# Layer norms behind cross attention and self-attention taken into those stages

## The chip, the cores and the metric

The kernel runs on one core of a Trainium2 chip, as one launch. The time is the device time of the whole program in microseconds (us). Lower is better.

## The reference

A two-layer Perceiver-like network over 32 batches of 64 tokens with 256 features (2048 tokens, in 16 tiles of 128 tokens, two batches in a tile). Each sublayer adds to X what it computes from the normalised X:

```
x = x + L0_xattn(layernorm(x), ctx)                 # softmax(x ctx^T) ctx
x = x + L0_attn(layernorm(x), ...)                  # gated delta net
x = x + L0_ffn(layernorm(x), ...)                   # mixture of 8 experts
x = x + L1_xattn(layernorm(x), ctx, ctx, bias, ...) # 16 heads of 16, bias and padding mask
x = x + L1_attn(layernorm(x), Q, K, V, O)           # 16 heads of 64, causal
x = x + L1_ffn(layernorm(x), gate, up, down)        # quantised gated network

layernorm(x) = (x - mean(x)) / sqrt(var(x) + 1e-5)  # over the 256 features, no gain
```

The change concerns the two norms behind L1_xattn and L1_attn.

## The kernel before, in words

X stays in SBUF as `X[128, 16, 256]`. The stages are functions, each with its own buffers, semaphores and instruction block. At its end every stage clears its semaphores and all engines meet at a barrier (`free_semaphores`, L64 and around), so no stage overlaps the next. The order of work on an engine is the order in which the code issues it; only semaphores tie the engines.

`stage_ln` (L66 to L93) computes the statistics of all tiles: on VectorE 16 `bn_stats` (in a hardware loop, L83), 16 `bn_aggr` into `mean_rstd` (L86), then Sqrt of the variance plus eps on ScalarE (L93) and a reciprocal on VectorE (L88). It stood behind the delta net, behind cross attention ("ln4") and behind the weight transposes for the last network ("ln5"). The first stage and the expert stage already compute the norm behind them in their own block.

`stage_feature_major` follows a norm: for each tile VectorE normalises (L1557), TensorE transposes (L1547), ScalarE copies into `xnT` (L1568), with two buffers.

`stage_cross_attention` works on half-tiles n = 0 to 31, two for a tile t, unrolled. VectorE has for each n: logits of n+1 (L1873), two copies of transposed probabilities pT (`keep`, L1880), and by turns the scaling (L1895, L1901) or, in odd n, the update of X of tile t-1 (L1909), which is followed by `keep(n, 3)`. TensorE: transposes (L1675), values (L1689), scales (L1707), projection (L1697), scores (L1665). Exponentials and the other copies are on ScalarE, masks and the output bias on GpSimd. The stage ends with `scaled(15)` and `update(15)`.

`stage_self_attention` works on units u of two tiles; TensorE projects q, k and v of unit u+1 while unit u is attended. Units 0 to 5 run in a hardware loop of two units, units 6 and 7 are unrolled. VectorE stages the input of the next unit (`stage_x`, xu, L2147) at the start of a unit, copies every second projection (L2097, L2100), does the softmax's sums (L2157 to L2171), half of zT (L2189) and the update of X (L2194). In the unrolled units, jobs that quantise the weights of the last network (L2245 to L2252) are mixed in.

`stage_ffn_weights` transposes these weights (L2276 on TensorE, L2288 and L2291 on ScalarE); VectorE has nothing to do in it.

The very first stage has, for its own norm, this order of waits on ScalarE:

```
act.wait_ge(m["eps_ready"], 1)                    # L206
for c, (lo, hi) in enumerate(WHOLE):
    act.wait_ge(m["var_ready"], hi)               # L208
    nc.scalar.activation(mr[:, lo:hi, 1], ..., ACT.Sqrt, bias=eps[:])   # L209
```

Of the kernel before, what the change touches and what calls it, by code (L numbers as in the profile page):

```python
# [7 lines left out]
ACT = mybir.ActivationFunctionType  # L8
# [7 lines left out]
P = 128  # L16
B, S, D = 32, 64, 256
S2 = 256
NT = B * S // P
DC = D // P  # L20
H = 16
LN_EPS = 1e-5
# [1545 lines left out]
                    nc.scalar.copy(xnT[:, :, bass.ds(i * P, P)], ps[:, p, 0:DC * P].rearrange("p (c t) -> p c t", c=DC)).then_inc(used, 1)  # L1568


def stage_cross_attention(nc, X, xnT, consts, a, kT_scr, v_scr):

    with ExitStack() as ctx:
        s = Scope(nc, ctx, "ca")
# [28 lines left out]
        rb = s.sb("rb", [P, 2 * DC, S])  # L1603
        oe = s.sb("oe", [P, 2, 2 * DC, S])
        oT = s.sb("oT", [P, DC, 2, S])
        ps = s.ps("ps", [P, 8, 512])
        VALUE, SIDE = 6, 7
        names = ("w_in wo_in q_made q_ready qm_ready bvb_ready bvo_made bo_ready bo_added pad_ready amb_ready s_made lg_ready exp_ready "
                 "pT_madeA pT_madeD pT_keptA pT_keptD pv_made rinv_ready rT_made rT_ready rw_ready r_made r_ready oe_ready oT_ready wo_made x_ready").split()
        m = {n: s.sem(n) for n in names}  # L1610
        kT_in, v_in, pm_in = ([s.sem(f"{n}{p}") for p in range(2)] for n in ("kT_in", "v_in", "pm_in"))
        block = ctx.enter_context(nc.Block())
# [139 lines left out]
        @block.scalar  # L1752
        def _(act):
            def exponentials(n, j0, j1):
                if n >= 2:
                    act.wait_ge(m["pT_madeD"], n * 2 - 2)
                if n >= 4:
                    act.wait_ge(m["rinv_ready"], n // 2 - 1)
                for j in range(j0, j1):
                    act.wait_ge(m["lg_ready"], n * PAIRS + j + 1)  # L1760
                    nc.scalar.activation(prob[:, n % 2, j], lg[:, n % 2, j], ACT.Exp, bias=mn[:, n % 2, j:j + 1],  # L1761
                                         scale=-1.0, accum_out=sums[:, n // 2 % 2, n % 2, j:j + 1]).then_inc(m["exp_ready"], 1)

            def keep(n, k):
                if n >= 2:
                    act.wait_ge(m["pv_made"], n - 1)
                act.wait_ge(m["pT_madeA"], n * 2 + k // 2 + 1)
                nc.scalar.copy(pT[:, n % 2, 2 * k:2 * k + 2], ps[:, 4, :]).then_inc(m["pT_keptA"], 1)  # L1768

            def turned(t):  # L1770
                act.wait_ge(m["rT_made"], t + 1)
                if t:
                    act.wait_ge(m["rw_ready"], t)
                nc.scalar.copy(rT[:], ps[0:2 * PAIRS, SIDE, D:D + P]).then_inc(m["rT_ready"], 1)

            def scales(t):
                act.wait_ge(m["r_made"], t + 1)
                act.wait_ge(m["q_made"], min(t + 4, NT))
                if t:
                    act.wait_ge(m["oe_ready"], t)  # L1780
                nc.scalar.copy(rb[:].rearrange("p x s -> p (x s)"), ps[:, SIDE, 0:D]).then_inc(m["r_ready"], 1)

            exponentials(0, 0, PAIRS)
            for n in range(NP):
                t, p = divmod(n, 2)
                more = n + 1 < NP
                if more:
                    exponentials(n + 1, 0, 4)
                keep(n, 0)
                if p:  # L1790
                    turned(t)
                elif t:
                    scales(t - 1)
                if more:
                    exponentials(n + 1, 4, 6)
                keep(n, 2)
                if more:
                    exponentials(n + 1, 6, 8)
            scales(NT - 1)

        @block.gpsimd
        def _(pool):
# [48 lines left out]

        @block.vector
        def _(dve):
            dve.wait_ge(m["w_in"], 64)

            def queries(t, b):
# [47 lines left out]
            def update(t):  # L1904
                dve.wait_ge(m["bo_added"], t + 1)
                dve.wait_ge(m["wo_made"], t + 1)
                if t + 2 <= NT:
                    dve.wait_ge(m["rT_ready"], t + 2)
                nc.vector.tensor_tensor(X[:, t, :], ps[:, SIDE, 0:D], X[:, t, :], ALU.add).then_inc(m["x_ready"], 1)  # L1909

            queries(0, 4)
            queries(1, 5)
# [5 lines left out]
            for n in range(NP):  # L1918
                t, p = divmod(n, 2)
# [17 lines left out]
                keep(n, 3)  # L1937
            scaled(NT - 1)
            update(NT - 1)


def stage_self_attention(nc, X, xnT, consts, a, w_ffn):

# [1 line left out]
    with ExitStack() as ctx:  # L1947
        s = Scope(nc, ctx, "sa")
# [14 lines left out]
        lg = s.sb("lg", [P, H, S])  # L1963
        prob = s.sb("prob", [P, H, S])
        mx = s.sb("mx", [P, H])
        pT = s.sb("pT", [P, HC, P])
        zT = s.sb("zT", [P, HC, P])
        ps = s.ps("ps", [P, 8, 512])
        names = ("w_in dve_step spacer xu_ready projA_made projA_used projD_made projD_used s_made s_used max_sub exp_ready prob_ready "
                 "pT_made pT_ready z_made zA_ready zD_ready o_made o_used v_ready").split()  # L1970
        m = {n: s.sem(n) for n in names}
        w_scale = s.sb("w_scale", [P, FFN_COLS // FFN_BLK])
        w_inv = s.sb("w_inv", [P, FFN_COLS // FFN_BLK])
# [130 lines left out]
        @block.scalar  # L2104
        def _(act):
            act.sem_inc(m["projA_used"], 1)
            act.sem_inc(m["zA_ready"], 1)

            def exponentials(i):
                act.wait_ge(m["max_sub"], i + 1)  # L2110
                nc.scalar.activation(prob[:], lg[:], ACT.Exp).then_inc(m["exp_ready"], 1)

            def attend(u, p, more):
                for t in range(2):
                    i = u * 2 + t

                    def fill(n):
                        if more:
                            leave(act, nc.scalar.copy, u + 1, 1 - p, FILL[t][n], FILL[t][n + 1], 0)

                    fill(0)
                    act.wait_ge(m["pT_made"], i + 1)
                    nc.scalar.copy(pT[:], ps[:, 4:6, :]).then_inc(m["pT_ready"], 1)
                    fill(1)
                    act.wait_ge(m["z_made"], i + 1)
                    nc.scalar.copy(zT[0:S], ps[0:S, 2:4, :]).then_inc(m["zA_ready"], 1)
                    if t == 0 or more:
                        exponentials(i + 1)
                    fill(2)

            leave(act, nc.scalar.copy, 0, 0, 0, NCH, 0)
            exponentials(0)
            with act.Fori(0, NU // 2 - 1) as g:
                attend(g * 2, 0, True)
                attend(g * 2 + 1, 1, True)
            attend(NU - 2, 0, True)
            attend(NU - 1, 1, False)

        @block.vector
        def _(dve):  # L2140
            dve.sem_inc(m["projD_used"], 1)
            dve.sem_inc(m["zD_ready"], 1)
            dve.sem_inc(m["o_used"], 1)
# [7 lines left out]
            def next_job(unrolled):  # L2151
                if unrolled and jobs:
                    jobs.pop(0)()
# [19 lines left out]
            def attend(u, p, more, unrolled=False):  # L2173
                for t in range(2):
                    i = u * 2 + t

                    def fill(n):
                        if more:
                            leave(dve, nc.vector.tensor_copy, u + 1, 1 - p, FILL[t][n], FILL[t][n + 1], 1)

                    if more and t == 0:
                        stage_x(u + 1, 1 - p)
                    fill(0)
                    next_job(unrolled)
                    fill(1)
                    if t == 0 or more:
                        less_maxima(i + 1)
                    dve.wait_ge(m["z_made"], i + 1)
                    nc.vector.tensor_copy(zT[S:P], ps[S:P, 2:4, :]).then_inc(m["zD_ready"], 1)  # L2189
                    fill(2)  # L2190
                    if t == 0 or more:
                        normalise(i + 1)
                    dve.wait_ge(m["o_made"], i + 1)
                    nc.vector.tensor_tensor(X[:, i, :], ps[:, 4, 0:D], X[:, i, :], ALU.add).then_inc(m["o_used"], 1)  # L2194
                    next_job(unrolled)

            stage_x(0, 0)
# [7 lines left out]
            attend(NU - 2, 0, True, unrolled=True)  # L2205
            attend(NU - 1, 1, False, unrolled=True)
            assert not jobs


FFN_BLK = 32  # L2210
# [287 lines left out]
def build_program(nc, a, out):  # L2498

    with ExitStack() as ctx:  # L2500
        s = Scope(nc, ctx, "main")
        X = s.sb("x", [P, NT, D])
# [19 lines left out]
            stage_moe_experts(nc, X, mean_rstd, consts, a, xn_scr, out_scr, idx_tab, gate_tab, early)  # L2522
        xnT = s.sb("xnT", [P, DC, B * S])
        stage_feature_major(nc, X, mean_rstd, consts, xnT, "fm3")
        stage_cross_attention(nc, X, xnT, consts, a, kT_scr, v_scr)
        stage_ln(nc, X, mean_rstd, "ln4")
        stage_feature_major(nc, X, mean_rstd, consts, xnT, "fm4")
        w_ffn = s.sb("w_ffn", [P, FFN_COLS])
        stage_self_attention(nc, X, xnT, consts, a, w_ffn)
        wT = s.sb("ffn_wT", [P, DC, 12 * P])  # L2530
        wdT = s.sb("ffn_wdT", [P, 2, 6, P])
        stage_ffn_weights(nc, consts, w_ffn, wT, wdT)
        stage_ln(nc, X, mean_rstd, "ln5")
        stage_feature_major(nc, X, mean_rstd, consts, xnT, "fm5")
        stage_ffn(nc, X, xnT, consts, wT, wdT, out)

# [107 lines left out]
```

## Time and profile before

| | |
|---|---|
| runs shown, median (lowest to highest), us | 1978.06 (1973.38 to 1980.46) |
| profiled execution, us | 1974.85 |
| its span, us | 1973.0 |
| mean granted TensorE clock | 0.826 |
| busy, share of the span | PE 74%, PEld 52%, DVE 54%, ACT 32%, POOL 20% |
| cross attention | about 1066 to 1286 us |
| self-attention | about 1308 to 1668 us |

PE is TensorE's multiplying, PEld its loading of weights, DVE VectorE, ACT ScalarE, POOL GpSimd, SP SyncE (it issues most DMAs). The page cuts the span into 40 slices of some 49 us and gives the busy share in tenths:

```profile
PE   5668988988649443899994999947899986594027
DVE  4458569296570447111113888734554565545971
ACT  2252443434302110112112888712222222235340
```

Slices 23 to 26 are cross attention, 27 to 34 self-attention. A time in a row is counted from the span's start.

### The profile page before, as it was taken

What the parts mean: (1) busy time and instruction counts of PE and PEld (TensorE: products, weight loads), DVE (VectorE), ACT (ScalarE), POOL (GpSimd) and SP (SyncE); (2) the same over time, 40 slices, a digit from 0 to 9 for tenths busy, and PEclk for the clock granted to TensorE, in tenths of its full rate; (3) what the DMA queues carried; (4) which work ended last, traced back from release to release, by engine and by line L of the source; (5) the groups of instructions that cost most, each with busy time, mean ns of one, the idle gap of its engine ahead of it and who ended that gap; (6) DMA issues with size and microseconds to landing.
All of it is one profiled execution on the core that took longest, in us unless ns stands there. A gap on an engine that the chain in (4) does not pass through costs nothing. (4 is left out here: it accounts for less than half of the span.)

```text
span 1973.0 us, 33765 instructions
## 1 busy us (share of the span) xinstructions
PE 1468.8 (74%) x12983; PEld 1016.4 (52%) x12983; DVE 1059.1 (54%) x2288; ACT 640.0 (32%) x1316; POOL 397.4 (20%) x522
## 2 busy tenths in 40 slices
PE   5668988988649443899994999947899986594027
PEld 2345856757427333566662777626667765241003
DVE  4458569296570447111113888734554565545971
ACT  2252443434302110112112888712222222235340
POOL 0025217053040002233422455400000000002400
PEclk9879688697667555899995999958999999697559
DMA  8404222123202040134413233230111000000001
GB/s 307 159 0 107 67 44 97 34 54 119 44 15 94 31 149 11 49 98 131 132 18 100 85 90 92 69 133 22 23 40 24 21 22 22 1 0 0 0 0 43
DMA packets 126885, 125.60 MB, mean 64 GB/s; under 512 B 46225, under 2 KB 108065, under 8 KB 125730
## 3 DMA queue, kind: packets, MB, share of 16 engines
q1 hardware_dynamic: 100194, 91.28, 15.7%
q10 hardware_dynamic: 20416, 24.12, 3.6%
q0 software_dynamic: 6144, 8.39, 2.3%
q8 instruction: 89, 1.46, 0.3%
q14 instruction: 42, 0.34, 0.1%
HBM read 83.92 MB, written 31.46 MB: 58 GB/s over the span
## 5 line engine op out<-in xcount | busy, mean ns | idle before, releaser
L2412 POOL TENSOR_SCALAR ff_u<-ff_u 128x2048 f32<-128x2048 f32 x6 | 34.5, 5749 | 553.9 <-ACT ff_u L2385 553.9
L1761 ACT ACTIVATE ca_prob<-ca_lg,ca_mn 128x256 f32<-128x256 f32 x256 | 127.4, 500 | 27.6 <-DVE ca_mn L1873 26.8
L1448 PE MATMUL ex_ps_h<-ex_xiT,moe_w 128*128 128x512 f32 x256 | 113.7, 603 | 1.3 <-DVE ex_xiT L1492 1.3
L1459 PE MATMUL ex_ps_y<-moe_w,ex_hT 128*128 128x256 f32 x512 | 112.4, 380 | 0.9 <-ACT ex_hT L1480 0.9
L1459 PEld LDWEIGHTS ex_ps_y<-moe_w,ex_hT 128*128 128x128 f32 x512 | 96.6, 190 | 15.9 <-issue 2.9
L1480 ACT ACTIVATE ex_hT<-ex_ps_h,moe_b 128x512 f32<-128x512 f32 x64 | 44.0, 687 | 175.7 <-PE ex_ps_h L1448 175.7
L1873 DVE CUSTOM_DVE_ANT_0 ca_lg<-ca_ps,ca_amb 128x256 f32<-128x256 f32 x256 | 93.0, 415 | 8.8 <-PE ca_ps L1665 8.0
L2349 PE MATMUL ff_ps<-main_xnT,main_ffn_wT 128*128 x192 | 84.3, 602 | 6.1 <-DVE main_xnT L2449 6.1
L2339 PE MATMUL ff_ps<-main_consts,ff_col 128*1 128x128 f32 x5 | 1.8, 352 | 115.1 <-DVE ff_col L2425 115.1
L2016 PE MATMUL sa_ps<-sa_xu,sa_wq 128*128 128x256 f32 x256 | 63.9, 406 | 29.8 <-DVE sa_xu L2147 14.8
L1422 POOL DMA_INDIRECT moe_out_scr<-ex_yg,moe_idx_tab x32 | 50.4, 1575 | 162.3 <-DVE ex_yg L1510 157.4
L1675 PE MATMUL ca_ps<-main_consts,ca_prob 128*128 128x128 f32 x512 | 73.1, 282 | 12.2 <-DVE ca_pT L1880 6.6
L1448 PEld LDWEIGHTS ex_ps_h<-ex_xiT,moe_w 128*128 128x128 f32 x256 | 49.5, 194 | 61.0 <-issue 58.9
L642 PE MATMUL dn_ps<-dn_wv,dn_ctxT 128*128 128x256 f32 x256 | 61.0, 394 | 26.4 <-DVE main_x L1031 26.4
L1675 PEld LDWEIGHTS ca_ps<-main_consts,ca_prob 128*128 128x128 f32 x512 | 56.1, 142 | 34.3 <-ACT ca_pT L1768 17.2
L642 PEld LDWEIGHTS dn_ps<-dn_wv,dn_ctxT 128*128 128x128 f32 x256 | 50.6, 198 | 41.5 <-issue 34.8
L2016 PEld LDWEIGHTS sa_ps<-sa_xu,sa_wq 128*128 128x128 f32 x256 | 50.8, 204 | 40.4 <-issue 16.0
L632 PE MATMUL dn_ps<-dn_ctxT,dn_wk 128*128 128x512 f32 x128 | 68.2, 682 | 4.0 <-ACT dn_kT L744 4.0
L2016 PE MATMUL sa_ps<-sa_xu,sa_wk 128*128 128x256 f32 x256 | 62.9, 385 | 8.7 <-ACT sa_k L2097 7.8
L399 DVE TENSOR_TENSOR dn_Ti<-dn_Ti,dn_prod 128x150 f32<-128x150 f32 (+15 forms) x144 | 65.9, 458 | 4.9
L1510 DVE SCALAR_TENSOR_TENSOR ex_yg<-ex_ps_y,moe_gate_tab,ex_gb 128x256 f32<-128x256 f32 x32 | 14.0, 479 | 101.4 <-PE ex_ps_y L1459 101.4
L396 DVE TENSOR_TENSOR dn_prod<-dn_Lg,dn_Ti 128x150 f32<-128x150 f32 (+15 forms) x144 | 65.4, 454 | 4.9
(355 smaller groups left out, 3394.3 us busy)
## 6 DMA issues: line engine op xcount, KB each, us to landing
moe_w<-in_L_ffn_W_dram SPq DMA_DIRECT2D x16, 1024.0 KB, 8.1
xa_ctxT<-in_ctxT_dram SPq DMA_DIRECT2D x32, 256.0 KB, 4.8
xa_ctxN<-in_ctx_dram SPq DMA_DIRECT2D x16, 512.0 KB, 6.5
kT_scr<-dn_kT ACTq DMA_DIRECT2D x16, 512.0 KB, 4.2
v_scr<-dn_v ACTq DMA_DIRECT2D x16, 512.0 KB, 4.9
ca_kT<-kT_scr SPq DMA_DIRECT2D x32, 256.0 KB, 2.7
ca_v<-v_scr SPq DMA_DIRECT2D x32, 256.0 KB, 2.7
sa_vs<-sa_v SPq DMA_DIRECT2D x16, 512.0 KB, 5.3
```

The costliest lines, as they stand in the source:

```text
L396: step.done(eng.tensor_tensor(made, Lg[:, slot, j, j + 1:].unsqueeze(1).to_broadcast(shape), Ti[:, slot, c0:last, j:j + 1].to_broadcast(sh ...
L399: step.done(eng.tensor_tensor(rest, rest, made, ALU.subtract))
L632: mm = nc.tensor.matmul(ps[:, 4 + f, :], wk[:, c, f * P:(f + 1) * P], ctxT[:, i % 2, c], start=(c == 0), stop=(c == DC - 1))
L642: mm = nc.tensor.matmul(ps[:, 6 + b, k * D:(k + 1) * D], ctxT[:, i % 2, c, b, k * P:(k + 1) * P], wv[:, c, :], start=(c == 0), stop=(c == ...
L1422: pool.indirect_dma_start(out_scr, bass.IndirectOffsetOnAxis(ap=idx_tab[:, e, c:c + 1], axis=0), yg[:, e % 2, c, :], None, compute_op=ALU. ...
L1448: mm = nc.tensor.matmul(ps_h[:, k % 4, :], w1[:, p, f, k * P:(k + 1) * P], xiT[:, p, f, :], start=(f == 0), stop=(f == DC - 1))
L1459: mm = nc.tensor.matmul(ps_y[:, c // 2, (c % 2) * D:(c % 2 + 1) * D], hT[:, k, c * P:(c + 1) * P], w2[:, p, k, :], start=(k == 0), stop=(k ...
L1675: mm = nc.tensor.transpose(ps[:, 4 + k % 2, (j * 2 + c) * P:(j * 2 + c + 1) * P], prob[:, n % 2, 2 * k + j, c * P:(c + 1) * P], ident)
L1761: nc.scalar.activation(prob[:, n % 2, j], lg[:, n % 2, j], ACT.Exp, bias=mn[:, n % 2, j:j + 1], scale=-1.0, accum_out=sums[:, n // 2 % 2, ...
L1873: nc.vector.tensor_tensor_reduce(lg[:, n % 2, j], ps[:, j % 4, j // 4 * S2:(j // 4 + 1) * S2], amb[:, n % 2], 1.0, 3e38, ALU.add, ALU.min, ...
L2016: mm = nc.tensor.matmul(bank[:, 0:UT], w[:, c, f * P:(f + 1) * P], xu[:, p, c, :], start=(c == 0), stop=(c == DC - 1))
L2349: mm = nc.tensor.matmul(ps[:, n % 4, :], wT[:, c, n * P:(n + 1) * P], xnT[:, c, bass.ds(g * GT, GT)], start=(c == 0), stop=(c == DC - 1))
```

## The change

The two calls of `stage_ln` behind cross attention and ahead of the last network go. Both attention stages get `mean_rstd`, a `stats` buffer, and four semaphores each. Behind each update of X VectorE waits for it and takes `bn_stats` of the tile; behind the last work of the stage come 16 `bn_aggr`, Sqrt on ScalarE and the reciprocal. For self-attention this stands ahead of the weight transposes.

```diff
 # stage_cross_attention
         @block.scalar
...
             scales(NT - 1)
+            act.wait_ge(m["ln_eps_ready"], 1)
+            act.wait_ge(m["var_ready"], NT)
+            nc.scalar.activation(mean_rstd[:, :, 1], mean_rstd[:, :, 1], ACT.Sqrt, bias=ln_eps[:]).then_inc(m["rstd_ready"], 1)
...
         @block.vector
         def _(dve):
+            nc.vector.memset(ln_eps[:], LN_EPS).then_inc(m["ln_eps_ready"], 1)
             dve.wait_ge(m["w_in"], 64)
...
                 nc.vector.tensor_tensor(X[:, t, :], ps[:, SIDE, 0:D], X[:, t, :], ALU.add).then_inc(m["x_ready"], 1)
+                dve.wait_ge(m["x_ready"], t + 1)
+                nc.vector.bn_stats(stats[:, t, :], X[:, t, :]).then_inc(m["stats_made"], 1)
...
             update(NT - 1)
+            dve.wait_ge(m["stats_made"], NT)
+            for i in range(NT):
+                nc.vector.bn_aggr(mean_rstd[:, i, :], stats[:, i, :]).then_inc(m["var_ready"], 1)
+            dve.wait_ge(m["rstd_ready"], 1)
+            nc.vector.reciprocal(mean_rstd[:, :, 1], mean_rstd[:, :, 1])
 # stage_self_attention
...
                     nc.vector.tensor_tensor(X[:, i, :], ps[:, 4, 0:D], X[:, i, :], ALU.add).then_inc(m["o_used"], 1)
+                    dve.wait_ge(m["o_used"], i + 2)
+                    nc.vector.bn_stats(stats[:, i, :], X[:, i, :]).then_inc(m["stats_made"], 1)
                     next_job(unrolled)
...
 # build_program
-        stage_cross_attention(nc, X, xnT, consts, a, kT_scr, v_scr)
-        stage_ln(nc, X, mean_rstd, "ln4")
+        stage_cross_attention(nc, X, mean_rstd, xnT, consts, a, kT_scr, v_scr)
         stage_feature_major(nc, X, mean_rstd, consts, xnT, "fm4")
         w_ffn = s.sb("w_ffn", [P, FFN_COLS])
-        stage_self_attention(nc, X, xnT, consts, a, w_ffn)
+        stage_self_attention(nc, X, mean_rstd, xnT, consts, a, w_ffn)
...
         stage_ffn_weights(nc, consts, w_ffn, wT, wdT)
-        stage_ln(nc, X, mean_rstd, "ln5")
         stage_feature_major(nc, X, mean_rstd, consts, xnT, "fm5")
```

Self-attention has the same memset, tail and Sqrt (with the same two waits) as cross attention.

## Rows read from the trace of the kernel before

**Rows 1.** Timeline, end of cross attention and norm (start, duration, engine, line, what, [idle before]).
```profile
1277.81 0.42 DVE L1909 TENSOR_TENSOR main_x<-ca_ps,main_x 128x256 f32<-128x256 f32 x1 [1.81 <-ACT ca_rT L1774]
...
1278.36 0.69 DVE L1880 COPY ca_pT<-ca_ps 128x512 f32<-128x512 f32 x1
...
1284.90 0.42 DVE L1909 TENSOR_TENSOR main_x<-ca_ps,main_x 128x256 f32<-128x256 f32 x1 [1.66 <-PE ca_ps L1697]
1286.24 1.28 ACT L93 ACT_TABLE_LOAD   x1 [4.49 <-PEq L64]
1286.31 0.06 DVE L80 MEMSET ln_eps<- 128x1 f32 x1 [0.98 <-PEq L64]
1286.61 5.33 DVE L83 BATCH_NORM_STATS2 ln_stats<-main_x  x16 [0.25 <-issue]
1291.98 1.17 DVE L86 BATCH_NORM_AGGREGATE main_mean_rstd<-ln_stats 128x2 f32<-128x6 f32 x16
1293.18 0.31 ACT L93 ACTIVATE main_mean_rstd<-main_mean_rstd,ln_eps 128x16 f32<-128x16 f32 x1 [5.66 <-DVE main_mean_rstd L86]
1293.53 0.25 DVE L88 RECIPROCAL main_mean_rstd<-main_mean_rstd 128x16 f32<-128x16 f32 x1 [0.38 <-ACT main_mean_rstd L93]
1295.01 0.79 DVE L1557 TENSOR_SCALAR fm_xn<-main_x,main_mean_rstd 128x256 f32 x2 [1.23 <-DVEq L1552]
```

**Rows 2.** Timeline, the norm ahead of the last network.
```profile
1676.81 0.06 DVE L80 MEMSET ln_eps<- 128x1 f32 x1 [8.98 <-PEq L64]
...
1685.56 0.78 DVE L1557 TENSOR_SCALAR fm_xn<-main_x,main_mean_rstd 128x256 f32 x2 [1.24 <-DVEq L1552]
```

**Rows 3.** Instructions of the norm's line L83 (duration min/median/max in ns).
```profile
L83 DVE BATCH_NORM_STATS2 ln_stats<-main_x x48: 407/410/429, 671.8 to 1682.1; - x48
```

**Rows 4.** Timeline, the seam of two units in self-attention.
```profile
1396.29 0.42 DVE L2194 TENSOR_TENSOR main_x<-sa_ps,main_x 128x256 f32 x1
1396.63 0.42 DVE L2147 TENSOR_SCALAR sa_xu<-main_xnT 128x512 f32 x1
...
1397.17 1.99 PE L2016 MATMUL sa_ps<-sa_xu,sa_wq 128*128 128x256 f32 x8 [1.03 <-DVE sa_xu L2147]
```

**Rows 5.** Timeline, behind an update of X in the middle of cross attention.
```profile
1181.66 0.69 DVE L1880 COPY ca_pT<-ca_ps 128x512 f32<-128x512 f32 x1 [0.46 <-PE ca_ps L1675]
```

**Rows 6.** Timeline, first norm of the program, ScalarE behind two waits.
```profile
6.37 0.36 DVE L241 BATCH_NORM_AGGREGATE xa_mr<-xa_stats 128x2 f32<-128x6 f32 x4
...
6.82 1.28 ACT L209 ACT_TABLE_LOAD   x1 [6.82 <-DVE xa_mr L241]
8.11 0.30 ACT L209 ACTIVATE xa_mr<-xa_mr,xa_eps 128x4 f32<-128x4 f32 x1
```

**Rows 7.** Timeline, from the expert stage into the transposing stage.
```profile
1051.30 0.25 DVE L1524 RECIPROCAL main_mean_rstd<-main_mean_rstd 128x16 f32<-128x16 f32 x1 [0.38 <-ACT main_mean_rstd L1484]
1052.94 0.79 DVE L1557 TENSOR_SCALAR fm_xn<-main_x,main_mean_rstd 128x256 f32 x2 [1.39 <-DVEq L1552]
```

**Rows 8.** Waits of TensorE, 1360 to 1600 (total us, times, longest).
```profile
PE sa_ps L2016 <- DVE sa_xu L2147: 6.7, 6, 1.3
```

**Rows 9.** Timeline, unrolled tiles of self-attention and the weight transposes.
```profile
1622.23 1.13 PE L2016 MATMUL sa_ps<-sa_xu,sa_wk 128*128 128x256 f32 x4 [0.84 <-DVE sa_k L2097]
...
1649.51 5.26 PE L2076 MATMUL sa_ps<-sa_wo,sa_zT 128*128 128x256 f32 x16 [4.98 <-DVE sa_zT L2189]
...
1659.84 1.23 DVE L2189 COPY sa_zT<-sa_ps 64x1024 f32<-64x1024 f32 x1 [0.75 <-PE sa_ps L2068]
...
1665.28 2.55 DVE L2252 TENSOR_TENSOR main_w_ffn<-main_w_ffn,sa_w_scale 128x2304 f32<-128x2304 f32 x1
...
1668.92 5.79 PE L2276 MATMUL fw_ps<-main_consts,main_w_ffn 128*128 128x128 f32 x36 [4.02 <-PEq L64]
```

**Rows 10.** Stretches (us, busy and count of PE, PEld, DVE, ACT, POOL, granted clock, DMA share, GB/s).
```profile
1345.00:1360.00 15.00, 6.94 (x18) 5.57 (x19) 7.28 (x9) 1.80 (x3) 0.00 (x0) 0.66 0.31 70
1360.00:1600.00 240.00, 219.57 (x2301) 169.91 (x2301) 126.06 (x162) 59.52 (x96) 0.00 (x0) 1.00 0.12 27
```

More of the change, by code:

```diff
@@ L1568, in _, with stage_cross_attention @@
                     nc.scalar.copy(xnT[:, :, bass.ds(i * P, P)], ps[:, p, 0:DC * P].rearrange("p (c t) -> p c t", c=DC)).then_inc(used, 1)
-def stage_cross_attention(nc, X, xnT, consts, a, kT_scr, v_scr):
+def stage_cross_attention(nc, X, mean_rstd, xnT, consts, a, kT_scr, v_scr):
     with ExitStack() as ctx:
@@ L1605, in stage_cross_attention @@
         oT = s.sb("oT", [P, DC, 2, S])
+        stats = s.sb("stats", [P, NT, 6])
+        ln_eps = s.sb("ln_eps", [P, 1])
         ps = s.ps("ps", [P, 8, 512])
@@ L1608, in stage_cross_attention @@
         names = ("w_in wo_in q_made q_ready qm_ready bvb_ready bvo_made bo_ready bo_added pad_ready amb_ready s_made lg_ready exp_ready "
-                 "pT_madeA pT_madeD pT_keptA pT_keptD pv_made rinv_ready rT_made rT_ready rw_ready r_made r_ready oe_ready oT_ready wo_made x_ready").split()
+                 "pT_madeA pT_madeD pT_keptA pT_keptD pv_made rinv_ready rT_made rT_ready rw_ready r_made r_ready oe_ready oT_ready wo_made x_ready ln_eps_ready stats_made var_ready rstd_ready").split()
         m = {n: s.sem(n) for n in names}
@@ L1939, in _, with stage_self_attention @@
             update(NT - 1)
-def stage_self_attention(nc, X, xnT, consts, a, w_ffn):
+            dve.wait_ge(m["stats_made"], NT)
[3 more added lines that the diff above has]
+            nc.vector.reciprocal(mean_rstd[:, :, 1], mean_rstd[:, :, 1])
+def stage_self_attention(nc, X, mean_rstd, xnT, consts, a, w_ffn):
     with ExitStack() as ctx:
@@ L1965, in stage_self_attention @@
         mx = s.sb("mx", [P, H])
+        stats = s.sb("stats", [P, NT, 6])
+        ln_eps = s.sb("ln_eps", [P, 1])
         pT = s.sb("pT", [P, HC, P])
@@ L1969, in stage_self_attention @@
         names = ("w_in dve_step spacer xu_ready projA_made projA_used projD_made projD_used s_made s_used max_sub exp_ready prob_ready "
-                 "pT_made pT_ready z_made zA_ready zD_ready o_made o_used v_ready").split()
+                 "pT_made pT_ready z_made zA_ready zD_ready o_made o_used v_ready ln_eps_ready stats_made var_ready rstd_ready").split()
         m = {n: s.sem(n) for n in names}
@@ L2137, in _ @@
             attend(NU - 1, 1, False)
+            act.wait_ge(m["ln_eps_ready"], 1)
+            act.wait_ge(m["var_ready"], NT)
+            nc.scalar.activation(mean_rstd[:, :, 1], mean_rstd[:, :, 1], ACT.Sqrt, bias=ln_eps[:]).then_inc(m["rstd_ready"], 1)
         @block.vector
         def _(dve):
+            nc.vector.memset(ln_eps[:], LN_EPS).then_inc(m["ln_eps_ready"], 1)
             dve.sem_inc(m["projD_used"], 1)
@@ L2207, in _ @@
             assert not jobs
+            dve.wait_ge(m["stats_made"], NT)
+            for i in range(NT):
+                nc.vector.bn_aggr(mean_rstd[:, i, :], stats[:, i, :]).then_inc(m["var_ready"], 1)
+            dve.wait_ge(m["rstd_ready"], 1)
+            nc.vector.reciprocal(mean_rstd[:, :, 1], mean_rstd[:, :, 1])
 FFN_BLK = 32
```

## The prediction

> **What bounds the kernel now.** I read the page first (busy shares, slices), then the timeline round the two layer norms that go, then the waits and the timeline of the two attention stages. The stages run one behind the other with a barrier between, so an end of a stage that moves moves all that follows. Between cross attention and self-attention the timeline shows VectorE alone at work: the last update of X at 1284.90, then the norm's own stage, then the first normalised tile of the transposing stage at 1295.01 [rows 1]. The same again ahead of the feed-forward network, from the norm's first instruction at 1676.81 to 1685.56 [rows 2]. So here VectorE is the bound, and TensorE has nothing to do. In the attention stages it is the other way: TensorE, VectorE and ScalarE take turns, and what counts is whether VectorE has a pause at the place where the new instruction goes in.
>
> **The prices.** A `bn_stats` lasts 0.41 us [rows 3], but the next starts 0.33 us behind it (16 in 5.33 us); 16 `bn_aggr` take 1.17; Sqrt 0.31 and the reciprocal 0.25, with 0.03 ahead of each [rows 1]. The new `bn_stats` reads the tile that the instruction ahead of it writes, and waits for its semaphore. So it starts behind that instruction's end (0.42, and 0.04 for the wait), while today the next instruction starts 0.34 us after the update's start [rows 4]. What follows is late by 0.42 + 0.04 + 0.33 - 0.34 = 0.45 us. In the hardware loop the addresses of X and stats come from registers; the only row for such work behind a wait is the loop's own start of a stage, and I put 0.13 us on it (an estimate: half of the 0.25 that stand ahead of the first `bn_stats`: 1286.31 + 0.06 to 1286.61, [rows 1]), so 0.58. Bounds: 0.33 (the wait costs nothing) and 0.85 (0.41 whole, plus the 0.25 and the wait, with nothing overlapped).
>
> The Trainium skill ("VectorE: DVE Perf Modes", section "The DRAIN you can't avoid") says that a semaphore between VectorE instructions costs nothing extra, since the pipe is emptied in any case. By it the price would be 0.33 in place of 0.45, and the sum below 2.3 us lower. The trace speaks against it: independent instructions start before the one ahead has ended (0.34 behind a 0.42) [rows 4], dependent ones cannot.
>
> **Cross attention, tiles 0 to 13: nothing.** The new `bn_stats` goes in behind the update of X in the odd half-tiles. Behind it in VectorE's queue is the copy of pT, which starts 0.46 us after VectorE has run dry, because it waits for TensorE's transposes [rows 5]. The added 0.04 + 0.33 fits into 0.46. If that cover were gone (the transposes earlier) it would cost 0.45 a tile, 6.3 in 14.
>
> **Its end.** Tile 14's update runs at 1277.81, and the copy follows at 1278.36, 0.55 behind, with hardly a pause; it needs 0.42 + 0.04 + 0.33 = 0.79 now, so 0.25 late, and the copy stands in the chain to the last tile (values, scales, projection, update) [rows 1]. Then, from the end of the last update (1285.32 + 0.25 = 1285.57): 0.04 + 0.41 for `bn_stats`, 0.04 + 1.17 for 16 `bn_aggr`, Sqrt 0.31, 0.03 + 0.25 for the reciprocal, 2.25 in all, and what stands between the last `bn_aggr` and Sqrt.
>
> That last piece is where I chose. Sqrt needs another ScalarE table than Exp, 1.28 us. In the norm's own stage ScalarE waits for one semaphore, and the load stands at 1286.24, long before the statistics are there [rows 1]: hidden. In the changed code two waits stand ahead of Sqrt (ln_eps_ready, var_ready). Of the Sqrt calls with a table load in the trace one has that form, two waits right ahead of it: the very first stage (L206, L208, L209). There the load did not run ahead: ScalarE was idle 6.82 us, until the last `bn_aggr` (6.37 + 0.36 = 6.73), then loaded from 6.82, and Sqrt began at 8.11 [rows 6]. That is 1.38 us from `bn_aggr` to Sqrt, against 0.03 in the norm's stage. I take 1.38. Bounds: 0.03 and 1.38. So the tail is 2.25 + 1.38 = 3.63 and ends at 1289.20.
>
> The Trainium skill ("ScalarE: Activation LUTs", section "What ACT_TABLE_LOAD costs") gives about 1.28 us for the load and another 1.38 of drain, 2.66 for a switch. The trace has the 1.28, and Sqrt starts 0.01 us behind it. By the page each tail would be 1.38 longer, the sum 2.8 higher.
>
> From the reciprocal's end to the first tile of the transposing stage the norm's exit takes 1.23 [rows 1]; out of the expert stage, a large one with many semaphores, it takes 1.39 [rows 7]. Cross attention is large too: 1.39 (bounds 1.23 and 1.55). First tile at 1290.59 in place of 1295.01: **-4.4 us**. ScalarE, GpSimd and SyncE have ended long before; no DMA is moved.
>
> **Self-attention.** At the seam of two units (tiles 1, 3, 5, 7, 9, 11) the update of X is followed on VectorE by the copy into xu, and TensorE's projections of the next unit wait for xu: update 1396.29, xu 1396.63, TensorE from 1397.17 after 1.03 us idle [rows 4]. TensorE's waits list it 6 times, 6.7 us, between 1360 and 1600 [rows 8]. These are the six of the seven seams that have an update ahead of xu; the one before 1360 has none. So 6 x 0.58 = **+3.5**, all of it on the path. Bounds 2.0 and 5.1. At the even tiles the next instruction is the copy of a projection whose bank TensorE needs again only after the transposes and another projection; I put nothing on it (bound 0.45 each, 2.7 in six).
>
> The four unrolled tiles: behind tile 12 comes a weight job of 2.5 us and then a copy for which TensorE waits (0.84 at 1622.23); behind tile 13 VectorE is full until the copy for which TensorE waits 4.98 at 1649.51; both move by 0.45: **+0.9**. Behind tile 14 VectorE has a pause of 0.75 ahead of zT: nothing. Behind tile 15 stands the last weight job, 1665.28, and with it the stage's end [rows 9]: 0.45, then the tail without its `bn_stats`: 0.04 + 1.17 + 1.38 + 0.31 + 0.03 + 0.25 = 3.18, together **+3.6**, since the weight transposes start only behind the barrier. The memset ahead of all lies under the weight DMAs.
>
> The weight transposes (1668.92, TensorE idle 4.02 before) [rows 9] will find TensorE idle for 7.7 us. Its clock was low after the long wait of the first seam [rows 10], and may be here. Half speed through the stage lengthens a stage of 5.8 us TensorE time that ScalarE's copies mostly cover: 0 to 1.2, I take **+0.5**.
>
> **The second norm's stage** goes: first instruction 1676.81 [rows 2]; the transposing stage has its first tile 0.40 later than a norm its memset (1.39 against 1286.31 - 1285.32 = 0.99) [rows 1, 7], so 1677.21 in place of 1685.56: **-8.35**.
>
> **Sum.** -4.4 + 3.5 + 0.9 + 3.6 + 0.5 - 8.35 = -4.2 us. The profiled execution took 1974.85 (span 1973.0): 1970.6. Its own time lies 3.2 under the median of the runs shown, 1978.06, by which it would be 1973.8. Forecast: halfway, 1972. About 0.3%, 5.9 us, is what a measurement of this kernel can tell from no change; -4.2 is below it.
>
> **Rivals.** (times from the same halfway base of 1976.4)
> - A, the table loads stay hidden: if the wait for ln_eps, long fulfilled, were taken by itself, both loads would run ahead as at 1286.24. -4.2 - 2 x 1.35 = -6.9, 1969.5. For: the load's place in the norm's stage. Against: the only row of the two-wait form.
> - B, cross attention has no room: the 0.46 pause is gone because VectorE falls behind as a whole (the page's slices have it at seven to eight tenths busy there). +14 x 0.45 = 6.3, net +2.1, 1978.5. Against: the copy waits for TensorE, so VectorE is ahead there, not behind [rows 5].
> - C, slower: TensorE's clock falls at the seams. The one long wait for xu, at the first seam, brought it down: 1345 to 1360 has a granted clock of 0.66, that is 10.2 of 15 us at the lower level (1.2 GHz of 2.4), some 5.1 us of TensorE time [rows 10]. The seams' pauses grow from 1.1 to 1.7 us. If each fall costs 5.1, one turns the sign (+0.9), and two are measurably slower: +6.0, 1982.4. Against: with pauses up to 1.3 the clock stayed at 1.00 over these 240 us [rows 8, 10].
> - D, the transposing stages run on the higher clock, since TensorE rests shorter ahead of them. Each has 8 rounds with one pair of transposes in the path; if these took some 0.15 us less (an estimate; no row has that stage at the higher clock), 1.2 a stage, 2.4 in all: -6.6, 1969.8.
>
> **How the numbers follow.** Main case 0.55, A 0.15, B 0.12, C 0.06, D 0.12. The main case's own spread (seams 2.0 to 5.1, exits, clock after the shift) is about 2.5 us either side: a fifth of it passes -5.9. With most of A and D: faster 0.30; slower: C and a little of B, 0.08; same 0.62. Range: from -9 (A and D together, short seams) to +3 (B) on bases of 1974.85 to 1978.06, 1966 to 1980.
>
> **What would show it.** ACT_TABLE_LOAD ahead of both new Sqrt, behind the last `bn_aggr`; 1.38 us between them. The copy of pT still 0.88 us behind the update in the middle of cross attention, 0.79 at tile 14. xu about 0.92 behind the update at the seams. First tiles of the two transposing stages 4.4 and, with self-attention longer by 8, in all 4.2 us earlier than now. Wrong if a seam costs nothing, if a table load stands ahead of the statistics, or if the clock in self-attention falls under 0.97.

## The result

The changed kernel takes 1974.01 us (median of 22 runs, 1967.91 to 1978.22), the kernel before 1978.54 (22 runs, 1973.38 to 1981.89). The ratio is 0.9977, with an interval of 0.9968 to 0.9985: 4.5 us shorter, 3.0 to 6.3. Forecast was 4.2 shorter. The profiled execution took 1974.35, its span is 1972.6 and its mean granted clock 0.823. That is only 0.5 less than the profiled execution before, so two single executions don't show the gain; stretches of them show where it comes from. The prediction took 0.3%, 5.9 us, as the least that can be told from no change; with 22 runs of each kernel the interval is 1.7 either side, and 4.5 is clear of it.

The timeline at the end of cross attention, changed kernel (start, duration, engine, line, what, idle before), against [rows 1]:

```profile
1279.26 0.42 DVE L1915 TENSOR_TENSOR main_x<-ca_ps,main_x 128x256 f32<-128x256 f32 x1 [1.81 <-ACT ca_rT L1776]
...
1279.72 0.43 DVE L1917 BATCH_NORM_STATS2 ca_stats<-main_x 128x6 f32<-128x256 f32 x1
1280.06 0.67 DVE L1886 COPY ca_pT<-ca_ps 128x512 f32<-128x512 f32 x1
...
1285.07 2.04 PE L1699 MATMUL ca_ps<-ca_wo,ca_oT 128*128 128x256 f32 x4 [2.05 <-DVE ca_oT L1907]
1287.22 0.42 DVE L1915 TENSOR_TENSOR main_x<-ca_ps,main_x 128x256 f32<-128x256 f32 x1 [2.30 <-PE ca_ps L1699]
1287.68 0.43 DVE L1917 BATCH_NORM_STATS2 ca_stats<-main_x 128x6 f32<-128x256 f32 x1
1288.14 1.17 DVE L1950 BATCH_NORM_AGGREGATE main_mean_rstd<-ca_stats 128x2 f32<-128x6 f32 x16
1289.38 1.28 ACT L1804 ACT_TABLE_LOAD   x1 [5.96 <-DVE main_mean_rstd L1950]
1290.68 0.31 ACT L1804 ACTIVATE main_mean_rstd<-main_mean_rstd,ca_ln_eps 128x16 f32<-128x16 f32 x1
1291.02 0.25 DVE L1952 RECIPROCAL main_mean_rstd<-main_mean_rstd 128x16 f32<-128x16 f32 x1 [1.72 <-ACT main_mean_rstd L1804]
1292.76 0.79 DVE L1557 TENSOR_SCALAR fm_xn<-main_x,main_mean_rstd 128x256 f32 x2 [1.49 <-DVEq L1552]
```

At tile 14 the copy of pT stands 0.80 behind the update; before it was 0.55. TensorE's projection of the last tile, the four products of L1699, takes 2.04; before, it took 1.41:

```profile
1283.39 1.41 PE L1697 MATMUL ca_ps<-ca_wo,ca_oT 128*128 128x256 f32 x4 [2.05 <-DVE ca_oT L1901]
```

With the late copy that puts the last update 0.86 later behind tile 14's (7.96 in place of 7.10). The granted clock over those last 5 to 6 us is 0.71 (before: 0.90). The profile of the kernel that leaves cross attention as it was ("Only self-attention", below) has the slow projection too, 2.05, so the change is not what brings it.

From the last update's end (1287.64) to the reciprocal's end (1291.27) are 3.63 us. The table load stands behind the last `bn_aggr`, and its 1.28 us lie open: Sqrt comes 1.37 behind it (1290.68 - 1289.31). From the last update to the first tile of the transposing stage are 5.54 us, in place of 10.11.

In the middle of cross attention, against [rows 5]:

```profile
1182.36 0.42 DVE L1915 TENSOR_TENSOR main_x<-ca_ps,main_x 128x256 f32<-128x256 f32 x1
1182.81 0.43 DVE L1917 BATCH_NORM_STATS2 ca_stats<-main_x 128x6 f32<-128x256 f32 x1
1183.24 0.69 DVE L1886 COPY ca_pT<-ca_ps 128x512 f32<-128x512 f32 x1
1184.41 0.42 DVE L1879 CUSTOM_DVE_ANT_0 ca_lg<-ca_ps,ca_amb 128x256 f32<-128x256 f32 x1 [0.48 <-PE ca_ps L1667]
```

The copy still starts 0.88 behind the update. The pause is filled, and the tile takes 12.47 us from update to update, as before (where two tiles took 12.61).

The seam of two units in self-attention, against [rows 4]:

```profile
1394.93 0.42 DVE L2213 TENSOR_TENSOR main_x<-sa_ps,main_x 128x256 f32 x1
1395.50 0.43 DVE L2215 BATCH_NORM_STATS2 sa_stats<-main_x  x1
1395.85 0.41 DVE L2166 TENSOR_SCALAR sa_xu<-main_xnT 128x512 f32 x1
```

Here `bn_stats` starts 0.15 behind the update's end, where it was 0.04 in cross attention: the trace has register work of the `bn_stats` line, 1395.40 to 1395.45, that waits for the update's semaphore and stands ahead of it. xu is 0.92 behind the update, in place of 0.34. TensorE's waits for it, 1345 to 1605, against [rows 8] (which has the six of the seven seams that have an update ahead):

```profile
PE sa_ps L2031 <- DVE sa_xu L2166: 18.2, 7, 8.2
```

The end of self-attention, the weight transposes and the next stage, against [rows 2, 9]:

```profile
1667.86 0.42 DVE L2213 TENSOR_TENSOR main_x<-sa_ps,main_x 128x256 f32<-128x256 f32 x1 [3.88 <-PE sa_ps L2091]
1668.32 0.43 DVE L2215 BATCH_NORM_STATS2 sa_stats<-main_x 128x6 f32<-128x256 f32 x1
1668.66 2.54 DVE L2278 TENSOR_TENSOR main_w_ffn<-main_w_ffn,sa_w_scale 128x2304 f32<-128x2304 f32 x1
1671.23 1.17 DVE L2231 BATCH_NORM_AGGREGATE main_mean_rstd<-sa_stats 128x2 f32<-128x6 f32 x16
1672.48 1.28 ACT L2155 ACT_TABLE_LOAD   x1 [8.79 <-DVE main_mean_rstd L2231]
...
1674.12 0.25 DVE L2233 RECIPROCAL main_mean_rstd<-main_mean_rstd 128x16 f32<-128x16 f32 x1 [1.72 <-ACT main_mean_rstd L2155]
...
1675.27 6.35 PE L2302 MATMUL fw_ps<-main_consts,main_w_ffn 128*128 128x128 f32 x36 [7.45 <-PEq L64]
...
1680.83 2.14 ACT L2317 COPY main_ffn_wdT<-fw_ps 128x128 f32<-128x128 f32 x12
1684.60 0.79 DVE L1557 TENSOR_SCALAR fm_xn<-main_x,main_mean_rstd 128x256 f32 x2 [10.22 <-DVEq L1552]
```

The weight transposes start 7.4 us behind the last update (before: 3.98). The same load lies open again. Behind the last copy (1682.97) the next stage's first tile comes after 1.6 us; before, with the norm between, after 9.5.

In the whole span the two first tiles stand only 2.25 and 0.96 earlier than before, since the changed profile is 1.73 late already at cross attention's first update of X (1107.55 against 1105.82), ahead of which the change adds only a memset. Counted from that update they come 4.0 and 2.7 earlier. From it to the last tile of the second transposing stage are 587.2 us, in place of 590.2, and the stages behind take 0.8 longer: hence the 0.4 that the spans differ.

### The profile page after: what moved, and what is told of

It is laid out like the page before. It is cut to its first block and busy times, and to the rows that moved or that the text cites. A ratio compares the mean times of both kernels' runs of the same rounds, so it can differ in the third digit from the quotient of the medians.

```text
span 1972.6 us, 33657 instructions
## 1 busy us (share of the span) xinstructions
PE 1471.9 (75%) x12983; PEld 1016.5 (52%) x12983; DVE 1060.5 (54%) x2288; ACT 640.1 (32%) x1316; POOL 397.4 (20%) x522
## 5 line engine op out<-in xcount | busy, mean ns | idle before, releaser
L2031 PE MATMUL sa_ps<-sa_xu,sa_wq 128*128 128x256 f32 x256 | 63.0, 402 | 33.0 <-DVE sa_xu L2166 18.2
```

What stands on the lines that cost most here:

```text
L2031: mm = nc.tensor.matmul(bank[:, 0:UT], w[:, c, f * P:(f + 1) * P], xu[:, p, c, :], start=(c == 0), stop=(c == DC - 1))
```

## The experiments

Each was timed against the kernel before on the same chip, and the chips differ from one group of experiments to the next, so ratios are compared and not times. Diffs are extracts, with `...` where lines are left out. They are against the changed kernel, but for the best version (against the kernel before) and the last (against the best version).

**The changed kernel again.**

> The changed kernel once more, beside the kernel before on this chip. By the sum: 4.2 us shorter than before (ratio 0.9979). A rival that the seams cost nothing and something else ate the gain would give the same time but xu 0.34 us behind the update in place of 0.92.

Measured: ratio 0.9977 (0.9968 to 0.9986), 1973.93 us. xu stands 0.9 behind the update, not the 0.34 of the rival. The late units of self-attention take 40.1 us from xu to xu, as in the first profile, where the kernel before takes 39.5. The time stands, and the seams do cost.

**Only cross attention takes its norm in.** Self-attention and the second norm's stage as before.

> Only cross attention takes its norm in; self-attention and the second norm's stage are as before. Theory: the first tile of the transposing stage comes 4.3 us sooner behind the first update of X, so 4.3 shorter than before (ratio 0.9978). Rival (both halves bring about the same): 2.1 shorter.

Measured: 0.9975 (0.9966 to 0.9984), some 4.9 us shorter. From the last update to the transposing stage 5.54 us, as in the changed kernel.

**Only self-attention takes its norm in.** Cross attention and the first norm's stage as before.

> Only self-attention takes its norm in. Theory: 6 seams at 0.56, 0.9 in the unrolled tiles, 3.4 at the stage's end and 0.5 in the weight transposes cost 8.2 us, and the norm's stage gives back 7.9 and the warmer clock 0.3: 0.0 against before (ratio 1.000). Rival (both halves bring about the same): 2.1 shorter than before (ratio 0.9989).

Measured: 1.0001 (0.9992 to 1.001). So, within 2 us either way, the whole gain is cross attention's, and the other half of the change brings nothing: what the norm's stage took is paid back at the seams and at the stage's end. The rival of two equal halves (0.9989 each) lies outside both intervals and falls.

**The table loaded early.**

In both stages; `ln_eps` gets a second column for the result.

```diff
...
             act.wait_ge(m["ln_eps_ready"], 1)
+            nc.scalar.activation(ln_eps[:, 1:2], ln_eps[:, 0:1], ACT.Sqrt)
             act.wait_ge(m["var_ready"], NT)
...
```

> The changed kernel with a one-element Sqrt ahead of the wait for the variances in both stages, so that the table is loaded while ScalarE has nothing to do. Theory (each load stands 1.3 us in the open): 2.6 us shorter than the changed kernel, 6.8 shorter than before (ratio 0.9966), and Sqrt starts 0.03 us behind the last bn_aggr. Rival (the load is covered by the exit of the stage or is drawn out by a drain of its own): no difference, or 5.3 us.

Measured: 0.9963 (0.995 to 0.9977), 1969.58 us. The interval overlaps that of the changed kernel, so by time alone a gain of 2.6 is likely and not shown. The trace shows it: the loads run at 1286.44 and 1664.22, behind ScalarE's last copies, and each of the two tails is 1.34 shorter (4.20 us from cross attention's last update to the first transposed tile in place of 5.54, and 6.07 from self-attention's to the weight transposes in place of 7.41).

**One wait in place of two.**

In both stages:

```diff
...
-            act.wait_ge(m["ln_eps_ready"], 1)
-            act.wait_ge(m["var_ready"], NT)
+            act.wait_ge(m["var_ready"], NT + 1)
...
-            nc.vector.memset(ln_eps[:], LN_EPS).then_inc(m["ln_eps_ready"], 1)
+            nc.vector.memset(ln_eps[:], LN_EPS).then_inc(m["var_ready"], 1)
```

> The changed kernel with one wait ahead of Sqrt in both stages in place of two: the memset of eps counts on var_ready and ScalarE waits for NT + 1, nothing else is touched. Theory (a lone wait goes with Sqrt itself, so the table load ahead of it runs early; two waits become an instruction of their own that holds up the load too): the load starts behind the last copy of the stage, 2.6 us shorter than the changed kernel, 7.1 shorter than before (ratio 0.9964). Rival (the load stays behind the waits whatever their number): as the changed kernel, 0.9977.

Measured: 0.9969 (0.9957 to 0.9981). The theory's 0.9964 and the rival's 0.9977 both lie inside, so the time doesn't decide; the trace does. Its timeline at the end of cross attention:

```profile
1281.47 1.28 ACT L1803 ACT_TABLE_LOAD   x1
1286.16 1.17 DVE L1949 BATCH_NORM_AGGREGATE main_mean_rstd<-ca_stats 128x2 f32<-128x6 f32 x16
1287.36 0.31 ACT L1803 ACTIVATE main_mean_rstd<-main_mean_rstd,ca_ln_eps 128x16 f32<-128x16 f32 x1 [4.62 <-DVE main_mean_rstd L1949]
```

The load has moved ahead by itself, right behind ScalarE's last copy, and Sqrt starts 0.03 behind the last `bn_aggr` in place of 1.37. Self-attention's tail is 1.34 shorter likewise. Nothing but the waits was changed, and the semaphore on which the memset counts. The trace also has instructions that only wait, which the timeline leaves out. In the changed kernel one of them, L1803's wait for `var_ready`, stands at 1289.34, 0.04 ahead of the load, while the wait for `ln_eps_ready` goes with Sqrt itself. With the single wait no such instruction stands there, and it is the wait for `var_ready` that goes with Sqrt. That settles why the load lay open: of two waits one becomes an instruction of its own, and here it was the late one. Whether the two waits in the other order would do as well, no run shows.

**`bn_stats` out of the path in self-attention.** Those of the seams go behind xu, those of tiles 12 and 13 into later pauses of VectorE. For this the staging of xu moves from the start of the next unit to the place behind the update; the order on VectorE there stays update, xu.

```diff
+            def moments(i):
+                dve.wait_ge(m["o_used"], i + 2)
+                nc.vector.bn_stats(stats[:, i, :], X[:, i, :]).then_inc(m["stats_made"], 1)
...
-                    if more and t == 0:
-                        stage_x(u + 1, 1 - p)
...
                     nc.vector.tensor_tensor(X[:, i, :], ps[:, 4, 0:D], X[:, i, :], ALU.add).then_inc(m["o_used"], 1)
-                    dve.wait_ge(m["o_used"], i + 2)
-                    nc.vector.bn_stats(stats[:, i, :], X[:, i, :]).then_inc(m["stats_made"], 1)
+                    if not unrolled and t == 1:
+                        stage_x(u + 2, p)
+                    if not (unrolled and u == NU - 2):
+                        moments(i)
                     next_job(unrolled)
...
```

> The changed kernel with the bn_stats of self-attention moved out of the path: at the seams behind xu instead of ahead of it, those of tiles 12 and 13 into later pauses of VectorE. Theory: the seam costs nothing (39.52 us from xu to xu, as before), 6 x 0.56 + 0.9 = 4.3 us shorter than the changed kernel, 8.8 shorter than before (ratio 0.9956). Rival (VectorE as a whole sets the pace of a unit, not the seam): no shorter than the changed kernel, 40.09 from xu to xu.

Measured: 0.9967 (0.9954 to 0.9979). The theory's 0.9956 lies inside, the changed kernel's 0.9977 too, so again the trace has to decide. Its timeline at a seam:

```profile
1436.28 0.42 DVE L2219 TENSOR_TENSOR main_x<-sa_ps,main_x 128x256 f32 x1
1436.62 0.42 DVE L2166 TENSOR_SCALAR sa_xu<-main_xnT 128x512 f32 x1
1436.96 0.42 DVE L2194 BATCH_NORM_STATS2 sa_stats<-main_x  x1
```

```profile
PE sa_ps L2031 <- DVE sa_xu L2166: 14.3, 7, 8.2
```

xu is 0.34 behind the update again, the late units take 39.5 us in place of 40.1, and TensorE waits 14.3 in place of 18.2: 3.9 less over the six seams (8.2 of either sum is the first seam, which has no update ahead). The rival's 40.09 from xu to xu did not come. `bn_stats`, the same instruction, costs nothing one place further back.

**A second `bn_stats` per tile in cross attention.**

```diff
                 dve.wait_ge(m["x_ready"], t + 1)
+                nc.vector.bn_stats(stats2[:, t, :], X[:, t, :])
                 nc.vector.bn_stats(stats[:, t, :], X[:, t, :]).then_inc(m["stats_made"], 1)
```

> The changed kernel with a second bn_stats of each tile in cross attention, into a buffer of its own. Theory (the cover is the 0.46 us pause ahead of the copy of pT, of which one bn_stats leaves 0.08): each of tiles 0 to 13 comes 0.25 later, 12.72 us a tile, and the last two 0.33, 4.2 us longer than the changed kernel, about as long as before (ratio 0.9998). Rival (the second pause, 0.48 ahead of the logits, covers it as well): 12.47 us a tile, only the last two cost, 0.7 longer than the changed kernel (ratio 0.998).

Measured: 0.9984 (0.9971 to 0.9996), and 12.47 us a tile up to tile 12, as in the changed kernel. The theory's 0.9998 lies outside, the rival's 0.998 inside.

```profile
1186.26 0.42 DVE L1916 TENSOR_TENSOR main_x<-ca_ps,main_x 128x256 f32<-128x256 f32 x1
1186.72 0.43 DVE L1918 BATCH_NORM_STATS2 ca_stats<-main_x 128x6 f32<-128x256 f32 x1
1187.06 0.41 DVE L1919 BATCH_NORM_STATS2 ca_stats<-main_x 128x6 f32<-128x256 f32 x1
1187.39 0.67 DVE L1887 COPY ca_pT<-ca_ps 128x512 f32<-128x512 f32 x1
1188.32 0.42 DVE L1880 CUSTOM_DVE_ANT_0 ca_lg<-ca_ps,ca_amb 128x256 f32<-128x256 f32 x1 [0.26 <-PE ca_ps L1668]
```

My theory fell here and the rival stood. The copy does come 0.25 later (1.13 behind the update), as worked out, but nobody misses it: the next pause, ahead of the logits, shrinks from 0.48 to 0.26, and the logits start 2.06 behind the update, when TensorE has their scores, as they did without it. TensorE itself takes the copied pT only 2.80 behind the update, in either kernel. The cover is both pauses. Only the end pays: 0.32 more from tile 14 to 15, and 0.33 more from there to the transposing stage.

**The best version: the second norm in the stage that leaves VectorE idle.** Cross attention as changed, with the early table load; self-attention as before; the norm behind it in the stage of the weight transposes.

```diff
-def stage_ffn_weights(nc, consts, w, wT, wdT):
+def stage_ffn_weights(nc, X, mean_rstd, consts, w, wT, wdT):
...
+        @block.vector
+        def _(dve):
+            nc.vector.memset(eps[:, 0:1], LN_EPS).then_inc(eps_ready, 1)
+            for i in range(NT):
+                nc.vector.bn_stats(stats[:, i, :], X[:, i, :]).then_inc(stats_made, 1)
+            dve.wait_ge(stats_made, NT)
+            for i in range(NT):
+                nc.vector.bn_aggr(mean_rstd[:, i, :], stats[:, i, :]).then_inc(var_ready, 1)
+            dve.wait_ge(std_ready, 1)
+            nc.vector.reciprocal(mean_rstd[:, :, 1], mean_rstd[:, :, 1])
...
+            act.wait_ge(eps_ready, 1)
+            nc.scalar.activation(eps[:, 1:2], eps[:, 0:1], ACT.Sqrt)
...
+            act.wait_ge(var_ready, NT)
+            nc.scalar.activation(mean_rstd[:, :, 1], mean_rstd[:, :, 1], ACT.Sqrt, bias=eps[:, 0:1]).then_inc(std_ready, 1)
```

> Cross attention takes its norm in, with the Sqrt table loaded early; self-attention is as before, and its whole norm (16 bn_stats, bn_aggr, Sqrt, reciprocal) stands in the stage of the weight transposes, where VectorE has nothing to do. Theory: -4.3 and -1.3 for the first, -8.3 for the second norm's stage, +0.6 since Sqrt and the reciprocal end a little behind the last copy: 13.3 us shorter than before (ratio 0.9933). Rival (bn_stats and the copies get in each other's way in that stage, or its length is set by VectorE): the stage grows by 2 us and more, 0.994 to 0.996.

Measured: 0.9927 (0.991 to 0.9943), 1960.57 us; the rival's 0.994 to 0.996 is out but for its edge. And once more, on another chip:

> e6_best once more on this chip, for comparison with e8_spread: ratio 0.9927, 14.4 us shorter than before. Theory of the clock (what the weight transposes take depends on how far the higher clock reaches into them): 7.2 us from their start to the last copy, as before, since TensorE rests only 4 us ahead of them.

Measured: 0.9931 (0.9918 to 0.9943). The timeline of the weight transposes in the first:

```profile
1661.25 1.28 ACT L2311 ACT_TABLE_LOAD   x1 [8.12 <-PEq L64]
...
1661.29 5.79 PE L2293 MATMUL fw_ps<-main_consts,main_w_ffn 128*128 128x128 f32 x36 [4.02 <-PEq L64]
...
1661.32 5.32 DVE L2301 BATCH_NORM_STATS2 fw_stats<-main_x 128x6 f32<-128x256 f32 x16
...
1666.28 2.14 ACT L2321 COPY main_ffn_wdT<-fw_ps 128x128 f32<-128x128 f32 x12
1666.68 1.17 DVE L2304 BATCH_NORM_AGGREGATE main_mean_rstd<-fw_stats 128x2 f32<-128x6 f32 x16
1668.16 0.45 ACT L2324 ACTIVATE main_mean_rstd<-main_mean_rstd,fw_eps 128x16 f32<-128x16 f32 x1
1668.64 0.25 DVE L2306 RECIPROCAL main_mean_rstd<-main_mean_rstd 128x16 f32<-128x16 f32 x1 [0.80 <-ACT main_mean_rstd L2324]
1670.34 0.79 DVE L1557 TENSOR_SCALAR fm_xn<-main_x,main_mean_rstd 128x256 f32 x2 [1.44 <-DVEq L1552]
```

All 16 `bn_stats` and `bn_aggr` lie beside the transposes and copies, which take what they took. Only the end of Sqrt and the reciprocal stick out, 0.5 us. From self-attention's last update to the next stage's first tile are 13.0 us, in place of 20.6. The repetition did not keep the 7.2 us of the expectation: from its start to the last copy that stage took 8.04 at a granted clock of 0.67 (7.14 at 0.76 in the first), behind the same 4 us of rest, so the clock there isn't settled by the rest ahead.

**`bn_aggr` tile by tile too**, on top of the best version. `spread` waits for a tile's `bn_stats` and takes its `bn_aggr`; the 16 at the stage's end go, but for the last.

```diff
                 nc.vector.bn_stats(stats[:, t, :], X[:, t, :]).then_inc(m["stats_made"], 1)
+                if t:
+                    spread(t - 1)
...
```

> The best kernel so far (e6_best) with cross attention's bn_aggr taken tile by tile too, one tile behind its bn_stats, so that only the last stands at the end. Theory (the pauses of VectorE in a tile cover a second small instruction, as they covered a second bn_stats): 12.47 us a tile as before, and 1.1 us less between the last bn_stats and Sqrt; 15.4 us shorter than before (ratio 0.9922). Rival (each spread bn_aggr waits for the bn_stats ahead of it and pushes the copy): as e6_best, 0.9927, or longer.

Measured: 0.9918 (0.9905 to 0.9931), 1961.85 us; not told from the best version (0.9931 on the same chip) by time. Its trace has 12.47 us a tile, and from the last update to the transposing stage 3.22 us, where the best version has 4.21: the 1.0 is there. At tile 14 the copy comes 0.08 later than without it.

## Why the prediction came out as it did

All in us, changed profile against the one before; the steps are those of the prediction, and the last three rows are what it left out:

| step | forecast | measured |
|---|---|---|
| cross attention, tiles 0 to 13 | 0 | 0 (12.47 a tile in both, but for two of before) |
| copy behind tile 14 | +0.25 | +0.25 |
| last update's end to reciprocal's end | 3.63 | 3.63 |
| from there to the first transposed tile | 1.39 | 1.49 |
| last update to first transposed tile, in all | -4.67 | -4.57 |
| each of 6 seams | +0.58 | +0.56 |
| tiles 12 and 13; tile 14 | +0.45 each; 0 | +0.46 from 12 to 13, +0.81 from 13 to 14; 0 from 14 to 15 |
| last update to weight transposes | +3.6 | +3.43 |
| weight transposes | +0.5 | +0.56 |
| their end to the next stage's first tile | -8.35 | -7.88 |
| that stage itself | 0 | -0.33 |
| projection of the last tile of cross attention | 0 | +0.6 |
| two tiles of before that took 12.61 | 0 | -0.28 |
| units of the loop, beyond the six seams | 0 | -0.7 in the first, +1.2 in the rest |

The first eleven rows add up to -4.57 + 0.25 + 3.4 + 1.3 + 3.43 + 0.56 - 7.88 - 0.33 = -3.8, and with the last three to -3.0, what this pair of profiles differs by from cross attention's first update to the last tile of the second transposing stage. The repetition's profile differs by 1.1 there, and the medians of the whole by 4.5. So the steps are seen one by one, but single profiles don't fix their sum to a microsecond. That the forecast of 4.2 lies 0.3 from the median's 4.5 is in part luck: the saving behind the weight transposes was put 0.5 too high, and the terms left out go both ways.

- **The table load** was the choice that mattered, and it was read from one row of the first stage [rows 6]. Both loads lay open. Rival A (they stay hidden) fell; with one wait it would have held, and its 2.7 are what the early load and the single wait give back in their traces. The one row has the form in full: there too an instruction that waits for `var_ready` alone stands ahead of the load (L208, at 6.77, the load at 6.82), and the wait for eps goes with Sqrt.
- **The Trainium skill** ("ScalarE: Activation LUTs", "What ACT_TABLE_LOAD costs") has 2.66 us for a switch with its drain. The rows have 1.28 for the load, and Sqrt 0.02 behind it: 1.30. On the sum of 2.8 that hung on it, the measurement decides against the drain.
- **The Trainium skill** ("VectorE: DVE Perf Modes", "The DRAIN you can't avoid") has a semaphore between VectorE instructions at nothing. The dependent `bn_stats` starts 0.45 behind an update of 0.42, where the independent xu started 0.34 behind it: 0.11 a time here, so the trace does not agree. The 2.3 us that the prediction hangs on this are too many: 0.12 at six seams, at tiles 12, 13 and 15 of self-attention and at tiles 14 and 15 of cross attention come to 1.3.
- **The upper bound of a seam** is 0.85 in the prediction, but its own terms give 0.42 + 0.04 + 0.25 + 0.41 - 0.34 = 0.78. The 0.56 that a seam cost lies inside both.
- **The exit** was 0.1 too short: 1.49 in place of 1.39. The gap behind the weight transposes came out 0.5 longer than worked out (1.62 against 1.15). In two of the profiles with the same code there ("Only self-attention" and the second `bn_stats`) it is 1.26. The 0.36 between them lies in one place: in both kinds VectorE is through the barrier 0.72 behind the last copy, and its next instruction, which sets up the loop (L1553), comes at 0.80 or at 1.16. Why, stays open.
- **The halfway base** missed: the profiled execution before lies 3.7 under the median of 22 runs, so the sum belonged to the median. By it the forecast would have been 1974.3; 1972 is 2 too low.
- **Rival B** (no room in cross attention, +6.3) was wrong in its mechanism, too. I took the pause ahead of the copy for the whole cover, and a second `bn_stats`, which overran it by 0.25 a tile, cost nothing.
- **Rival C** (the clock falls at the seams) may be there in small; over 1360 to 1600 as a whole the granted clock is 0.99, above the 0.97 that the prediction names as its sign. In three of the six profiled kernels that have `bn_stats` ahead of xu (the changed kernel, its repetition, the early load) one unit of the loop is about 2 us longer than in the others, and the changed kernel's clock from 1360 to 1400 is 0.96; of the six without it none has such a unit. Such a fall would cost 2 us, not the 5.1 that I had put on it, which was read from a much longer wait. Over the six seams together (from the second xu to the last) the six kernels with `bn_stats` in the path take 245.6 to 248.7 us, 246.9 on average, those without 242.1 to 244.1, 243.2 on average: 3.7 more, of which the seams' own 6 x 0.56 are 3.4. Six kernels of each kind, one profile each, don't show that the seam is the cause of the rest: it stays open.

```profile
1360.00:1400.00 40.00, 34.94 (x365) 25.95 (x365) 20.91 (x27) 8.61 (x14) 0.00 (x0) 0.96 0.12 28
1400.00:1600.00 200.00, 181.32 (x1911) 140.08 (x1910) 108.56 (x144) 49.27 (x79) 0.00 (x0) 1.00 0.12 26
```

  These are stretches of the changed kernel, with the granted clock third from the end; against [rows 10].
- **Rival D** (the transposing stages run on the higher clock): the second one partly did (0.72 from 1684 to 1690; before, 0.50 from 1685.5 to 1691), and was 0.33 shorter, not 1.2. The first stayed at the lower level (0.50).
- **The weight transposes'** +0.5 met +0.56 (granted clock 0.70 in place of 0.76), but the cause is not shown. From start to last copy five of the seven kernels with the longer rest ahead of that stage took 7.63 to 7.76, and four of the five without took 7.08 to 7.14; the exceptions are 6.92 and 8.14 on the one side and 8.04 on the other. The term may be a price of the change or noise of the clock.

## What to carry to other kernels

Work that is merged into a stage costs what it pushes there, not its own length: the same 0.4 us instruction was free in one stage, cost 0.56 a time at a seam where another engine waits for the next instruction, and was free again one place further back. Before merging, look for a neighbouring stage in which the engine has nothing to do at all: the norm laid beside the weight transposes gave 7.6 us in the trace where the norm laid into self-attention gave none in time. And give the first use of a new activation function a single wait, or a small call ahead of it: with two waits its table load stood in the open here, 1.3 us each time.

## What the runs showed of the hardware that I had not expected

- A table load ran ahead of a single wait, but not ahead of two: 1.37 us between the last `bn_aggr` and Sqrt against 0.03. Of the two, the wait written last, just ahead of Sqrt, was the one that became an instruction of its own and held up the load.
- A 0.25 us delay of an instruction, 14 times over, left the tile at 12.47 us: the next pause in the same engine's queue served as cover too, since TensorE took the copied pT only 1.0 us behind the late copy's end.
- Stages whose code is the same take different times from one execution to the next: the stage of the weight transposes 6.92 us at a granted clock of 0.80, 8.14 at 0.66. Differences of a few us in a whole span are not to be read from two profiles.
